# Attention on one core: VectorE's work beside the max passes spread over later steps, token projections copied out by ScalarE with their bias added by GpSimd

**Profiler page.** The page is one execution under the profiler, slowest core; times in us unless marked ns, Lnnn a source line. Parts: engine busy times, 40 slices in busy tenths (PEclk is TensorE's granted clock), DMA queues, the critical chain, the costliest instruction groups (busy, mean ns, idle before and its releaser), DMA issues. The chain is left out here.

```text
span 3495.1 us, 54825 instructions
## 1 busy us (share of the span) xinstructions
PE 2715.0 (78%) x15830; PEld 1191.2 (34%) x15837; DVE 2356.8 (67%) x4505; ACT 1630.7 (47%) x2841; POOL 1255.4 (36%) x1940
## 2 busy tenths in 40 slices
PE   3767655999989999999779999999999995553452
PEld 1333321333333333333213333333333332442231
DVE  5888855776767777777267776767777772787224
ACT  2544421555655555555515555556555554332110
POOL 4354413233323342332133232333333421355573
PEclk8888775999999999999869999999999997776675
DMA  1500001001011010110010010010100100000336
GB/s 59 169 7 11 6 0 59 26 33 41 16 49 36 29 47 25 41 38 20 3 55 32 25 47 31 35 38 19 50 34 29 47 11 7 18 13 9 93 98 166
DMA packets 138035, 137.21 MB, mean 39 GB/s; under 512 B 39611, under 2 KB 104153, under 8 KB 137728
## 3 DMA queue, kind: packets, MB, share of 16 engines
q1 hardware_dynamic: 127488, 122.28, 10.7%
q0 software_dynamic: 10240, 11.25, 1.1%
HBM read 79.44 MB, written 63.05 MB: 41 GB/s over the span
## 5 line engine op out<-in xcount | busy, mean ns | idle before, releaser
L1232 ACT ACTIVATE s_pt<-s_scoreT 128x512 f32<-128x512 f32 x2048 | 1111.1, 596 | 843.8 <-PE s_scoreT L1343 696.6
L993 DVE TENSOR_REDUCE s_mg<-s_score 128x32 f32<-128x1024 f32 x1024 | 1241.1, 1222 | 357.0 <-PE s_score L1305 334.8
L1350 PE MATMUL s_psV<-s_pt,s_v_aug 128*64 128x512 f32 x4096 | 1071.0, 600 | 1.3 <-ACT s_oT L1216 0.9
L1305 PE MATMUL s_score<-s_ka,s_qa 96*64 96x512 bf16 x4096 | 650.8, 396 | 103.2 <-DVE s_mg L993 71.1
L1343 PE MATMUL s_scoreT<-s_qa,s_ka 99*64 99x512 bf16 x4096 | 649.1, 387 | 47.1 <-ACT s_pt L1232 38.0
L896 POOL TENSOR_TENSOR s_mg<-s_mg,s_mx 128x512 f32<-128x512 f32 x64 | 67.0, 1047 | 1149.5 <-DVE s_mx L1000 1149.5
L1343 PEld LDWEIGHTS s_scoreT<-s_qa,s_ka 99*64 99x64 bf16 x4096 | 226.7, 110 | 622.5 <-ACT s_pt L1232 459.4
L1350 PEld LDWEIGHTS s_psV<-s_pt,s_v_aug 128*64 128x64 f32 x4096 | 292.9, 137 | 186.7 <-ACT s_oT L1216 18.0
L1305 PEld LDWEIGHTS s_score<-s_ka,s_qa 96*64 96x64 bf16 x4096 | 234.9, 112 | 345.8 <-DVE s_mg L993 135.7
L1601 POOL DMA_INDIRECT slot_x<-s_rows,s_slot_b x128 | 127.8, 999 | 118.8 <-DVE s_slot_b L1719 79.5
L1914 POOL DMA_INDIRECT pair_y<-s_ye,s_xe x128 | 125.1, 977 | 71.5 <-issue 37.6
(11 more groups left out here) (267 smaller groups left out, 3378.5 us busy)
## 6 DMA issues: line engine op xcount, KB each, us to landing
parts_dram<-s_parts SPq DMA_DIRECT2D x32, 768.0 KB, 3.3
s_ka<-parts_dram SPq DMA_DIRECT2D x128, 96.0 KB
s_qa<-parts_dram SPq DMA_DIRECT2D x128, 96.0 KB
slot_x<-s_empty SPq DMA_DIRECT2D x16, 516.0 KB, 7.0
s_xe<-slot_x SPq DMA_DIRECT2D x32, 258.0 KB, 2.7
pair_y<-s_empty SPq DMA_DIRECT2D x16, 512.0 KB, 7.0
s_ka<-parts_dram SPq DMA_DIRECT2D x128, 64.0 KB
s_qa<-parts_dram SPq DMA_DIRECT2D x128, 64.0 KB
```

What stands on the lines that cost most here:

```text
L993: dve.tensor_reduce(mg[s % 2][:, i, :], score[:, i % 2, :, :].rearrange("p b n -> p (b n)").rearrange("p (g n) -> p g n", g=GROUPS), AX.X, ...
L1232: act.activation(pt[:, h, i % 2, :], scoreT[:, h, :], ACT.Exp, scale=SCALE).then_inc(exp_done, 1)
L1305: last = pe.matmul(score[c * TILE:(c + 1) * TILE, i % 2, half, :], qa[r][0:KROWS, h, bass.ts(2 * t + c, TILE)], ka[r][0:KROWS, h, bass.ts( ...
L1350: last = pe.matmul(psV[h * VW:(h + 1) * VW, :], v_aug[p][:, t, h, :], pt[:, h, i % 2, :], start=(t == 0), stop=(t == TPB - 1))
```

**Timings so far.**

| what | value |
|---|---|
| median time | 3495.95 us |
| profiled execution, time / span | 3496.88 us / 3495.1 us |
| busy in the span: PE, DVE, ACT, POOL | 78%, 67%, 47%, 36% |
| 640 to 3000 us, the attention for the most part: PE, DVE, ACT busy | 2115.18, 1621.67, 1296.50 us of 2360 |
| granted TensorE clock in that stretch | 0.96 of full speed |
| one plain step (start of L1350 to start of the next, 1439.89 to 1441.62 us) | 1.73 us |
| reduction of a unit, L993 | 1222 ns |
| bias and copy of a token tile on VectorE, L1028 | 555 ns |
| output scaling, L1036 to L1042, 1439.11 to 1439.91 us | 0.80 us |
| row sums and stores of them, L1045 to the next L993, 1439.83 to 1441.17 us | 1.34 us |
| `join_groups`, L1000 and L1002, 1442.49 to 1443.43 us | 0.94 us |
| `split_max`, L1012 to the next L993, 1443.51 to 1445.61 us | 2.10 us |

**Task.**

```python
def _attn_level(x, w_qkv, b_qkv):
    qkv = (x @ w_qkv + b_qkv).reshape(B, T, 3, H, hd)
    q, k, v = ...
    scores = jnp.einsum('bhtd,bhsd->bhts', q, k) * D ** (-0.5)
    attn = jax.nn.softmax(scores, axis=-1)
    entropy = jnp.mean(-jnp.sum(attn * jnp.log(attn), axis=-1) / max_ent)
    out = jnp.einsum('bhts,bhsd->bhtd', attn, v)
    return out, entropy          # out as (B, T, D)

def _fractal(x, w_qkv, b_qkv, depth):
    out, entropy = _attn_level(x, w_qkv, b_qkv)
    if depth < MAX_DEPTH:
        gate = (entropy < ENTROPY_THRESHOLD).astype(x.dtype)
        return out + gate * _fractal(out, w_qkv, b_qkv, depth + 1)
    return out
```

**Modification.** After each max pass VectorE now does less at once: after step 0 of a slot it only scales the outputs (`outputs`); the row sums (`row_sums`) follow after step 2 (for the half that ends at step 0) and step 12 (for the half of step 10), `split_max` after step 3 instead of step 1, `join_keys` after step 14 instead of 11. The token projections t4 to t7 move from steps 2, 3, 5, 7 of the slot p = 2 to its steps 9, 13 and to steps 4, 6 of the slot p = 3. In the slots ScalarE copies them out, without the bias (the first ones of a level stay with VectorE, also without it), and GpSimd adds the bias where it sorted heads into `v_aug` and `q_tm` with plain copies. GpSimd's `values(0)`, `values(1)` move from p = 2 to p = 3. The turned-back output is made by eight fp32 matmuls per half, each with 64 columns of `oT` as its weights and 66 columns of the identity moving, in place of four 128x128 transposes; `turn_max` becomes a matmul into fp32.

```diff
-TM_AT = {1: {9: 0, 13: 1, 14: 2, 15: 3}, 2: {2: 4, 3: 5, 5: 6, 7: 7}}
+TM_AT = {1: {9: 0, 13: 1, 14: 2, 15: 3}, 2: {9: 4, 13: 5}, 3: {4: 6, 6: 7}}
...
-                    pool.tensor_copy(v_aug[r][:, :, :, V_AT:V_AT + HD], of(2))
-                    pool.tensor_copy(v_aug[r][:, :, :, K_AT:K_AT + HD], of(1))
-                    pool.tensor_copy(q_tm[r][:, :, :, :], of(0)).then_inc(v_ready, 1)
+                    pool.tensor_tensor(v_aug[r][:, :, :, V_AT:V_AT + HD], of(2), bias(2), ALU.add)
+                    pool.tensor_tensor(v_aug[r][:, :, :, K_AT:K_AT + HD], of(1), bias(1), ALU.add)
+                    pool.tensor_tensor(q_tm[r][:, :, :, :], of(0), bias(0), ALU.add).then_inc(v_ready, 1)
...
-                    if with_max(s):
+                    if p == 3 and not last:
+                        room_of(s + 1, level)
+                        wait_apart(pool, misc_free, use(level, s, "t7") + 1 + BEGIN, preset)
+                        values(0)
+                        values(1)
+                        squares(s + 1, level)
+                    elif with_max(s):
                         squares(s + 1, level)
                         room_of(s + 1, level)
...
                             if name == "p1":
-                                half_done((s - 1) % PAIRS, 1, (s - 1) // PAIRS, count)
+                                outputs((s - 1) % PAIRS, 1, (s - 1) // PAIRS, count)
...
-                            elif name[0] == "t":
-                                if name == "t0":
-
-                                    dve.wait_ge(v_ready, level * SLOTS + (b * PAIRS + 4))
-                                add_bias(int(name[1]), count)
                             elif name == "o0":
-                                half_done(p, 0, b, count)
+                                outputs(p, 0, b, count)
...
                         if i == 1 and with_max(s):
-
                             join_groups(s + 1)
+                        if i == 2 and s > 0:
+                            row_sums((s - 1) % PAIRS, 1, (s - 1) // PAIRS)
+                        if i == 3 and with_max(s):
                             split_max((p + 1) % PAIRS, s + 1)
-                        if i == 11 and with_max(s):
+                        if i == 12:
+                            row_sums(p, 0, b)
+                        if i == 14 and with_max(s):
                             join_keys(s + 1, level)
...
+                def to_qkv(j, count):
+                    act.wait_ge(misc_full, count)
+                    act.activation(qkv[:, j, :], misc[:, 0:3 * D], ACT.Copy).then_inc(misc_free, 1)
...
+                used = ident[:, :].rearrange("p (h c) -> p h c", h=2)[:, :, 0:OW]
+
                 def turn_out(th, count, copied):
                     pe.wait_ge(out_copied, copied + BEGIN)
                     pe.wait_ge(misc_free, count + BEGIN)
                     for j in range(TPB // 2):
-                        last = pe.transpose(misc[:, bass.ts(j, P)], oT[:, th, bass.ts(j, P)], ident[:, :])
+                        for c in range(2):
+                            last = pe.matmul(misc[c * TILE:(c + 1) * TILE, j * 2 * OW:(j + 1) * 2 * OW],
+                                             oT[:, th, bass.ts(2 * j + c, TILE)], used, start=True, stop=True)
                     last.then_inc(misc_full, 1)
```

More of the change, by code:

```diff
@@ L569 @@
 V_AT, K_AT, ONE_AT, ONES = 0, HD, 2 * HD, 2 * HD
+OW = 2 * HD + 1
 GROUPS = 32
@@ L679, in stage_attention @@
         misc = ctx.enter_context(nc.psum_tensor("s2_misc", [P, HALF], F32))
-        misc_bf = misc[:, :].bitcast(BF16)
         consts_in = sem("consts_in")
@@ L878, in of, with bias @@
                         return qkv[:, :, part * D:(part + 1) * D][:, :, heads].rearrange("p t (h c) -> p t h c", h=2)
-                    pool.tensor_copy(v_aug[r][:, :, :, V_AT:V_AT + HD], of(2))
-                    pool.tensor_copy(v_aug[r][:, :, :, K_AT:K_AT + HD], of(1))
-                    pool.tensor_copy(q_tm[r][:, :, :, :], of(0)).then_inc(v_ready, 1)
+                    def bias(part):
+                        return (b_tm[:, part * D:(part + 1) * D][:, heads].rearrange("p (o h c) -> p o h c", o=1, h=2)
+                                .broadcast_to([P, TPB, 2, HD]))
+                    pool.tensor_tensor(v_aug[r][:, :, :, V_AT:V_AT + HD], of(2), bias(2), ALU.add)
+                    pool.tensor_tensor(v_aug[r][:, :, :, K_AT:K_AT + HD], of(1), bias(1), ALU.add)
+                    pool.tensor_tensor(q_tm[r][:, :, :, :], of(0), bias(0), ALU.add).then_inc(v_ready, 1)
                 def halve(tile, width):
@@ L938, in slot @@
                         stage(level, b + 1)
[L939 to L942, removed]
                     if start is not None:
@@ L1023, in copy_max, with keep_first, outputs @@
                     dve.wait_ge(misc_full, count)
-                    dve.tensor_copy(mT[:, :], misc_bf[0:SPLITS * 2 * TPB, 0:P]).then_inc(misc_free, 1)
-                def add_bias(j, count):
+                    dve.tensor_copy(mT[:, :], misc[0:SPLITS * 2 * TPB, 0:P]).then_inc(misc_free, 1)
+                def keep_first(j, count):
                     dve.wait_ge(misc_full, count)
-                    dve.tensor_tensor(qkv[:, j, :], misc[:, 0:3 * D], b_tm[:, :], ALU.add).then_inc(misc_free, 1)
-                def finish(p, th, b, count):
+                    dve.tensor_copy(qkv[:, j, :], misc[:, 0:3 * D]).then_inc(misc_free, 1)
+                def outputs(p, th, b, count):
                     n = TPB // 2
                     dve.wait_ge(misc_full, count)
-                    o = misc[:, :].rearrange("p (t h c) -> p t h c", t=n, h=2)
+                    o = misc[:, 0:n * 2 * OW].rearrange("p (t h c) -> p t h c", t=n, h=2)
                     z = o[:, :, :, ONE_AT]
@@ L1044, in finish, with row_sums @@
                                       ALU.mult).then_inc(misc_free, 1)
-                    dve.tensor_reduce(dots[:, :, th * n:(th + 1) * n].rearrange("p h t -> p t h"), prod[:, :, :, :],
-                                      AX.X, ALU.add)
+                def row_sums(p, th, b):
+                    n = TPB // 2
+                    d = dots[:, :, th * n:(th + 1) * n].rearrange("p h t -> p t h")
+                    dve.tensor_reduce(d, prod[:, :, :, :], AX.X, ALU.add)
                     dve.drain()
-                    d = dots[:, :, th * n:(th + 1) * n].rearrange("p h t -> p t h")
                     dve.tensor_tensor(d, d, rz[:, th, :, :], ALU.mult)
-                def half_done(p, th, b, count):
-                    finish(p, th, b, count)
                     if th == 1:
@@ L1075, in slot @@
                                 copy_max(count)
-                            elif name[0] == "t":
-                                if name == "t0":
-                                    dve.wait_ge(v_ready, level * SLOTS + (b * PAIRS + 4))
-                                add_bias(int(name[1]), count)
                             elif name == "o0":
-                                half_done(p, 0, b, count)
+                                outputs(p, 0, b, count)
                             elif name == "o1":
-                                half_done(p, 1, b, count)
+                                outputs(p, 1, b, count)
+                                dve.drain()
+                                row_sums(p, 1, b)
+                                dve.drain()
                         if i == 1 and with_max(s):
                             join_groups(s + 1)
+                        if i == 2 and s > 0:
+                            row_sums((s - 1) % PAIRS, 1, (s - 1) // PAIRS)
+                        if i == 3 and with_max(s):
                             split_max((p + 1) % PAIRS, s + 1)
-                        if i == 11 and with_max(s):
+                        if i == 12:
+                            row_sums(p, 0, b)
+                        if i == 14 and with_max(s):
                             join_keys(s + 1, level)
@@ L1144, in body @@
                         if f"t{j}" not in FIRST_AT.values():
-                            add_bias(j, first_use(level, f"t{j}") + 1)
+                            keep_first(j, first_use(level, f"t{j}") + 1)
                     for i in range(STEPS):
@@ L1149, in body @@
                         if name[:1] == "t":
-                            add_bias(int(name[1]), first_use(level, name) + 1)
+                            keep_first(int(name[1]), first_use(level, name) + 1)
                     join_groups(0)
@@ L1238, in slot @@
                             raise_gaps(s + 1, level)
-                        for name in uses_at(s, i - 1):
-                            count = use(level, s, name) + 1
+                        for of, name in ([(s, n) for n in uses_at(s, i - 1)] if i > 0 else
+                                         [(s - 1, n) for n in uses_at(s - 1, STEPS - 1)] if s > 0 else []):
+                            count = use(level, of, name) + 1
```

(8 more changed lines are left out.)

**Outcome.** The kernel now needs 2.7% less time.

The changed kernel takes 3408.5 us (median of 4 runs, 3399.91 to 3410.58) against 3501.55 us for the kernel before on the same chip (median of 4 runs, 3495.23 to 3511.24): ratio 0.9727, 95% interval 0.9695 to 0.9759, so 93 us less. The profiled execution took 3407.14 us, its span is 3405.0 us.

A forecast was written before the change was run, and what follows sets the result against it. The prediction took TensorE to set the attention's pace, losing time where VectorE falls behind. It summed 56 us of waits plus 24 us of clock minus 25 us for turned outputs to 55 us saved, so 3440 us, range 3390 to 3485.

The forecast's parts named there:

- Main cause: Attention, after steps 0 and 1: VectorE's other work, 5.2 us in one lump, makes step 4's unit 2.08 us late.
- Size of that term: TensorE's waits for VectorE, about 1.5 us a slot, fall to about 0.6: 0.9 us x 62 slots = 56 us saved.
- The clock: Slot p = 2 after the long wait: without the fall to the lower clock, 14 x 1.7 = 24 us more saved.
- The turned outputs: Sixteen short fp32 passes take 0.85 us against 0.66 us for four transposes: +0.2 us x 128 = 25 us cost.
- the way to slower: Turned outputs' short passes run one after the other as in the router: +157 us, near 3573 us; slower by over 0.5%: 0.11.
- ScalarE's copies and GpSimd's additions: ScalarE's new copies fit in its idle 0.64 us a step, GpSimd is far from full; nothing counted for either.

**Why the prediction was right, and where it was wrong.**

The prediction was 3440 us (range 3390 to 3485), 55 us faster; measured were 3408.5 us, 93 us faster. The direction and the main cause were right; most of the other terms were not, and their errors partly cancel, so that the total lies in the range owes something to luck.

- Main cause: VectorE had some 5 us of other work in one lump after steps 0 and 1 of every slot, the reduction of a later unit ended late, and TensorE stood still at step 4's unit. That was the prediction's first step, and it is shown from both sides: the spread alone in the kernel before gave 91 us (ratio 0.9739), and the changed kernel with only the lump put back took 3505.43 us, ratio 0.9993 to the kernel before. It is the spacing that counts: in p = 2 the lump and the spread work differ by 0.15 us in length, and steps 3 to 6 by 1.74 us.

- Size of that term: 80 us were forecast (0.9 us of waits saved in each of 62 slots, 56 us, and 24 us for the lower clock behind them), and 91 us came with the spread alone. The wait was taken as 1.5 us a slot from two rows that sum TensorE's waits (93.5 us). The pitch of step 3 gives 1.88, 0.59, 2.45 and 1.98 us above its plain value in the four slots, 1.7 us on average; the waits shown in the same steps are 1.70, 0.41, 1.88 and 1.79 us, since they count only the time in which the matmul pipe stood empty, and nothing for the clock behind them. (In p = 2 it is the projection of step 3 that waits, until VectorE has read the tile of step 2.) The lump was read as 5.2 us in one slot, where the row sums took 1.34 us; in 50 of 54 slots they took 1.00 to 1.14 us. And the work was moved with its old durations: in its new place the split of the maxima takes 1.15 us in p = 3, not 2.10, as it no longer runs against GpSimd's subtraction. With the spread alone 0.8 us came back at step 5 of p = 0, where 1.3 us were forecast; in the changed kernel it was 1.6 us, for GpSimd's additions, told below, and nearly none in p = 2 and 3, where 0.4 to 0.6 us were forecast.

- The clock: 24 us were forecast, from a stretch at the lower clock in each of 14 slots p = 2. The trace before has one in 6 of these and in 5 other slots behind the stall at step 3. These go, but there are more at the wait for `qa`: TensorE's granted clock was at its lower level (1.2 GHz) for 54.6 us of the two levels' slots before and for 30.7 us after, nine falls instead of 16. At 1.9 us each (steps 3 to 6 of p = 0 in the kernel before, with the clock down and up: 10.65 and 8.75 us) that is about 13 us by estimate. Each of the nine that are left lies at the wait for `qa` at the turn to p = 2.

- The turned outputs had the wrong sign. The prediction took 0.85 us for sixteen short fp32 passes in place of 0.66 us, 25 us more. This is how the changed kernel's timeline shows them (products, turned half, next scores):

```profile
1404.52 1.02 PE L1368 MATMUL s_psV<-s_pt,s_v_aug 128*64 128x512 f32 x4
1405.38 0.63 PE L1379 MATMUL s_misc<-ident,s_oT 128*64 128x66 f32 x16
1405.85 0.60 PE L1361 MATMUL s_scoreT<-s_qa,s_ka 99*64 99x512 bf16 x4
```

  TensorE goes on 0.47 us after the first pass; with the transposes it went on after 0.59 us and also began 0.09 to 0.14 us later. By the pitch of steps 0 and 10 a half saves 0.24 to 0.29 us. The trace before had the price: the token projection, also fp32 on two halves of the array, spends 0.64 us of pitch on two passes of 384 columns per half, 0.83 ns a column, and 8 x 66 columns at that rate are 0.44 us. The router's passes, which were taken for the way to slower, load full-width weights and nothing runs beside them: one starts every 0.11 us, where here two start together every 0.058 us, one on each half of the array. The Trainium skill (TensorEngine Tiling (Array Packing), Key Properties) says that tiles work independently, with weight loads and matmuls side by side; the trace agrees, sixteen loads (0.14 us each) and sixteen passes fit in 0.47 us. Yet in the kernel before this part by itself gave nothing (ratio 0.999, 0.997 to 1.0009): TensorE waited 12 us more for VectorE and for the load of `qa`, and was at the lower clock for 105.8 us instead of 54.6, 31 falls instead of 16, which is about 28 us by estimate, against 34 us saved (2.1 us in each of 16 batch elements). Why the clock falls more often there, no run shows.

- ScalarE's copies and GpSimd's additions were counted as nothing. That failed, for GpSimd above all. Its additions, 0.72 us where a copy took 0.40 us, hold up VectorE's short instructions at the start of p = 0; with plain copies there, a kernel that leaves out the bias of those columns, the time was 19 us less than the changed kernel's (ratio 0.9672 to the kernel before). This is also the largest part of why moving the tiles off VectorE gave nothing by itself (ratio 1.0018), although it took 112 x 0.555 = 62 us of work from it: step 3 of p = 2 was 1.9 us shorter, but p = 0 became 1.3 us longer and 0.8 us were lost again at steps 8 and 12 of p = 2. ScalarE's 112 copies themselves fit in its idle time in the changed kernel. But ScalarE comes late at step 8 of p = 2, where it copies products and splits `qk` ahead of its exponentials. With the projection of step 7 moved away, TensorE arrives sooner and the step takes 2.35 us instead of 1.73, as it does in p = 1 of both kernels. In the changed kernel (ScalarE, then TensorE's next scores, which start 0.3 us late and take longer):

```profile
1113.09 0.60 ACT L1228 ACTIVATE s_oT<-s_psV 128x512 f32<-128x512 f32 x1
1113.77 0.63 ACT L1224 ACTIVATE s_parts<-s_qk 128x512 bf16<-128x512 f32 x1
1114.30 2.17 ACT L1244 ACTIVATE s_pt<-s_scoreT 128x512 f32<-128x512 f32 x4
...
1114.94 0.89 PE L1361 MATMUL s_scoreT<-s_qa,s_ka 99*64 99x512 bf16 x4
```

- Not forecast at all: the step at the end of p = 1, where TensorE waits for the next batch element's `qa`, grew by 0.7 us. TensorE comes to it 2.0 us earlier in a batch element and goes on only 1.3 us earlier. What holds the load is not shown.

The parts do not add: 91 us for the spread, 2 us and -3 us for two others, 93 us for all. Putting the tiles back into their old steps costs about 13 us once the lump is gone. In the changed kernel this gain and that of the turned outputs are nearly cancelled by GpSimd's additions, ScalarE's late step and the longer wait for `qa`.

**What to carry to other kernels.**

When an engine that is busy 67% of the time stops the one that sets the pace, look for the step in which its work comes in one lump, and move the lump before moving work to another engine: here 62 us of work taken off VectorE gave nothing, in part because the engine that took it over held VectorE up elsewhere, and spreading the lump over other steps gave 91 us. Measure a wait by the pitch between equal steps, not by the wait rows alone, and in more than one slot. Look at the clock too: here a faster part came with more time at the lower level. Work that is moved does not keep its duration: look what the neighbour engine does at its new place.

**What the runs showed of the hardware.**

How long VectorE's short instructions last depends on what GpSimd does beside them: 0.17 us with GpSimd idle, 0.25 to 0.27 us beside its copies of 0.40 us, 0.61 us beside its additions of 0.72 us. The longest was seen with the tiles moved off VectorE alone, a multiplication of 128x8 beside a GpSimd instruction of 2.13 us:

```profile
1153.12 1.83 DVE L1053 TENSOR_TENSOR s_dots<-s_dots,s_rz 128x8 f32<-128x8 f32 x1
...
1152.79 2.13 POOL L863 TENSOR_TENSOR s_qk<-s_qk,s_parts 128x1024 f32<-128x1024 f32 x1
```

The reductions are untouched: 1.22 us for the one from PSUM, 0.28 us for the row sums' own from SBUF, in every neighbourhood. The Trainium skill (SBUF — State Buffer, Who interferes with whom) says that VectorE's copies, casts and tensor_scalar can share an interface with GpSimd, and operations with two SBUF inputs do, that the one issued first keeps it for its whole instruction, and that `tensor_reduce` does not take part; the trace agrees, though one with two SBUF inputs (the subtraction into `all_dot`, 0.16 us) was never held in the slots p = 0 of the changed kernel. What it costs is set by the length of GpSimd's instruction, not by VectorE's own: eight instructions of 1.6 us in all took 3.5 us there.
